# A transformer layer on one core: the softmax reciprocals' round trip through DRAM put ahead of the attention outputs'

## The diff under test

The inversion on VectorE moves from step 3 to step 1 of the iteration. On SyncE the store of the reciprocals moves ahead of the outputs' way back, and the two loads of x move to steps 17 and 22, with the residual x now ahead of the next x. The computation stays as it is.

```diff
                 for step in range(STEPS):
-                    if c is not None and step == 3:
+                    if c is not None and step == 1:
+                        recips_out(c, par)
+                    if c is not None and step == 2:
                         outputs_back(c, par)
-                    if c is not None and step == 5:
-                        recips_out(c, par)
-                    if c is not None and step == 8:
+                    if c is not None and step == 4:
                         recips_back(c, par)
-                    if xn is not None and step == 8:
+                    if xn is not None and step == 22:
                         sp.wait_ge(s_xT, 2 * xn)
                         sp.dma_start(x_in[:, :, :], xv[xn]).then_inc(s_x, 16)
-                    if c is not None and step == 9:
+                    if c is not None and step == 17:
                         if past(c, 1):
                             sp.wait_ge(s_out, 32 * (c - 1))
                         sp.dma_start(x1[par][:, :, :], xv[c]).then_inc(s_res, 16)
...
                         xr = x1[par]
-                        if step == 3:
+                        if step == 1:
                             invert(c)
```

## What the kernel has to compute

```python
# x: (16, 512, 256) float32, 16 heads of 16, FFN 256 -> 1024 -> 1024 -> 256
def attn(x):                       # x is layer-normed
    q, k, v = (split_heads(x @ W + b) for W, b in ((Wq, bq), (Wk, bk), (Wv, bv)))
    att = einsum('bhtd,bhsd->bhts', q, k) / sqrt(16)
    att = softmax(where(causal, att, -inf))
    o = merge_heads(einsum('bhts,bhsd->bhtd', att, v))
    y = o @ Wo + bo
    return (y - mean(y)) * rsqrt(var(y) + eps) * gamma + beta

x = x + attn(layernorm(x))
x = x + ffn(layernorm(x))          # three products with signs +1/-1, relu between
```

## Baseline

| | |
|---|---|
| time, median of 3 runs | 1402.06 us (1401.98 to 1403.14) |
| profiled execution, its span | 1402.33 us, 1400.6 us |
| TensorE busy | 1308.9 us (93%) |
| VectorE busy | 937.5 us (67%) |
| ScalarE busy | 736.3 us (53%) |
| GpSimd busy | 415.0 us (30%) |
| stores outs<-osum, 256 KB, to landing | 2.1 us (median) |
| loads x_in and x (the residual), 512 KB, to landing | 6.3 and 7.3 us (median) |

### One profiled run, no edit

One profiled execution on the slowest core, in us unless ns is written; L12 is line 12 of the kernel. 1 busy time (PEld: TensorE's weight loads), 2 busy tenths in 40 slices (PEclk: granted clock), 3 DMA queues, 4 the chain that ended last, 5 costly groups with the idle time before them and its releaser, 6 DMA issues. The chain is left out here.

```text
span 1400.6 us, 27384 instructions
## 1 busy us (share of the span) xinstructions
PE 1308.9 (93%) x9946; PEld 644.4 (46%) x9946; DVE 937.5 (67%) x1813; ACT 736.3 (53%) x956; POOL 415.0 (30%) x688
## 2 busy tenths in 40 slices
PE   4897789999999999999999999999999998999999
PEld 2333344544545454454545445454545444444554
DVE  6974767767675776767686775867677675844262
ACT  2164365656466565646546564655655563654421
POOL 1331324233232323324232332323233332323110
PEclk9999899999999999999999999999999999999999
DMA  6213021220303122030302213040211203020200
GB/s 181 88 33 114 28 92 42 78 79 24 125 17 108 42 79 78 24 127 17 128 21 88 69 40 110 17 140 17 96 53 73 64 23 117 17 79 16 75 18 15
DMA packets 70358, 92.89 MB, mean 66 GB/s; under 512 B 11244, under 2 KB 41548, under 8 KB 70220
## 3 DMA queue, kind: packets, MB, share of 16 engines
q1 hardware_dynamic: 70220, 91.09, 19.8%
HBM read 36.97 MB, written 25.69 MB: 45 GB/s over the span
## 5 line engine op out<-in xcount | busy, mean ns | idle before, releaser
L588 ACT ACTIVATE probs<-psB,exp_scale 128x1024 f32<-128x1024 f32 x320 | 356.2, 1113 | 274.7 <-PE psB L1152 273.4
L1245 PE MATMUL psC<-h1h,w 128*128 128x512 f16 x992 | 379.6, 383 | 1.6 <-issue 1.6
L1245 PE MATMUL psC<-h1l,w 128*128 128x512 f16 x992 | 377.3, 380 | 0.0
L512 POOL TENSOR_SCALAR_AFFINE_SELECT probs<-probs 128x256 f32<-128x256 f32 (+1 forms) x448 | 196.7, 452 | 405.9 <-ACT probs L588 405.8
L520 POOL TENSOR_SCALAR_AFFINE_SELECT diag<-diag 128x1024 f32<-128x1024 f32 x104 | 113.6, 1093 | 326.9 <-ACT diag L596 326.9
L596 ACT ACTIVATE diag<-psA 128x1024 f32<-128x1024 f32 x104 | 106.6, 1025 | 100.4 <-PE psA L1075 99.7
L1174 PE MATMUL psV<-probs,vv 128*32 128x512 f32 (+3 forms) x2048 | 152.8, 439 | 6.8 <-POOL probs L512 5.5
L1245 PEld LDWEIGHTS psC<-h1h,w 128*128 128x128 f16 x992 | 96.9, 98 | 132.8 <-issue 48.5
L906 DVE SCALAR_TENSOR_TENSOR h1l<-psC,h1h 128x512 f16<-128x512 f32 x124 | 84.1, 688 | 87.9 <-ACT h1h L621 87.1
L1245 PEld LDWEIGHTS psC<-h1l,w 128*128 128x128 f16 x992 | 97.5, 98 | 87.6 <-issue 1.6
L906 DVE SCALAR_TENSOR_TENSOR h2l<-psC,h2h 128x512 f16<-128x512 f32 x124 | 84.9, 684 | 73.0 <-ACT h2h L621 73.0
(11 more groups left out here) (211 smaller groups left out, 1884.3 us busy)
## 6 DMA issues: line engine op xcount, KB each, us to landing
outs<-osum SPq DMA_DIRECT2D x64, 256.0 KB, 2.1
x_in<-in_L_attn_x SPq DMA_DIRECT2D x16, 512.0 KB, 6.3
qS<-qkh SPq DMA_DIRECT2D x32, 256.0 KB
kS<-qkh SPq DMA_DIRECT2D x32, 256.0 KB, 2.9
att<-outs SPq DMA_DIRECT2D x32, 256.0 KB
rsum<-recips SPq DMA_DIRECT2D x32, 256.0 KB
x<-in_L_attn_x SPq DMA_DIRECT2D x16, 512.0 KB, 7.3
out<-x SPq DMA_DIRECT2D x32, 256.0 KB, 2.2
```

Source lines behind the costliest of these rows:

```text
L512: last = pool.affine_select(out=d, in_=d, compare_op=ALU.is_ge, fill=0.0, base=0, pattern=[[0, d.shape[1]], [1, P]], channel_multiplier=-1)
L588: act.activation(probs[:, slot(par, u), :, :], psB[:, :, :], ACT.Exp, scale=exp_scale[:, 0:1]).then_inc(s_exp, 1)
L1245: done = pe.matmul(c_bank(c, m), w1[:, k, m * P:(m + 1) * P], h1[part][:, k, :], start=(k == 0 and part == 0), stop=(k == KF - 1 and part ...
```

## On the chip

The edit saved 1.7% of the run time.

The changed kernel took 1379.88 us (median of 4 runs, 1376.92 to 1383.29) against 1402.60 us beside it: a ratio of 0.9831, with a 95% interval of 0.9809 to 0.9852. That is 22.7 us less.

The account below looks back on a forecast made before the run. TensorE, busy 93% of the span, was taken to bound the kernel. Projection waits removed, 13 us, less some 4 us moving elsewhere, gave 9 to 10 us: 1392.5 us, range 1387 to 1399, with a 0.86 chance of faster.

Parts of the forecast that it names:

- The step numbers of the loads and of the inversion: SyncE and VectorE: x loads still issued right behind the reciprocals, only in swapped order; the inversion does not move.
- The reciprocals were to land in about 3 us: SyncE's queue: without att traffic ahead, the reciprocals' store lands in about 3 us instead of 4.3.
- the way back to start 2.6 us sooner: SyncE's queue: store issued 1.4 us sooner and landing faster, so the reciprocals' way back starts near 691, 2.6 us sooner.
- The rival of a late residual that blocks GpSimd: GpSimd's first add of step 19: late residual costs some fourteen rows about half a microsecond each; 1409 us, slower at 0.05.
- three terms of the sum: TensorE at the projection: nearly all of 8.8 us plus about 2.6 each from two rows, 13 us, less some 4.
- The waits to be won: TensorE's projection, held by the division: 17.7 us in eleven waits, 8.8 of it in the steady stretch; 13 us to go.
- waits that would move elsewhere: Deduction of some 4 us from the 13 us won at the projection, leaving 9 to 10 us.
- One more step: VectorE at the division: it stood 1.29 us there; with the way back 2.6 us sooner that wait goes altogether.

## Review

### Why the prediction was wrong in its size

The cause of the measured outcome is one swap on SyncE's queue: the 32 KB of reciprocals are stored ahead of the 512 KB of outputs instead of behind them. With that swap alone the kernel took 1380.73 us, with only the two loads of x exchanged 1403.00 us, and with all of the change 1379.88 us, against 1402.60 us before (1400.46 us beside the two partial kernels). The direction was foreseen, and so was the mechanism; the gain was forecast at 9 to 10 us and came out at 22.7 us. Most of it is TensorE's wait for the division at the projection, which fell from 23.8 to 7.3 us; some 3 us are the low clock behind such waits.

What held:

- The step numbers of the loads and of the inversion were said to move nothing. They did not: all engines but SyncE run the same order, and the loads still go out within 2.2 us of the reciprocals' way back.
- The reciprocals were to land in about 3 us and the way back to start 2.6 us sooner. The store landed in 1.8 us instead of some 4.5, and the way back started 4.0 us sooner after the inversion (median 2.6 instead of 6.6 us). The Trainium skill, page "DMA: Bandwidth & Descriptors", section "Queues, rings and completion order", says that each DMA engine takes the descriptors of one ring in order. The traces agree: behind 512 KB, 256 KB and none of the outputs the store landed after some 4.5, 3.7 and 1.8 us.
- The rival of a late residual that blocks GpSimd did not come: TensorE's wait for the masked probabilities stayed at 5.5 to 5.6 us.

What failed, three terms of the sum:

- The waits to be won were read from the rows of the matmuls: 17.7 us in eleven waits, 13 us of it to be removed. On those rows 12.4 us went, so that figure was good for what it measured, and it measured too little. The matmuls' ends in the trace are modelled and reach past the next one's start (0.38 us long, one every 0.22 us), so those rows hide 0.16 us of every wait and shorter ones whole. The weight loads of the same projection waited 23.8 us in thirteen places before and 7.3 us in four after, 16.5 us less; counted from each matmul's start to the next one's, the projection won 16.2 us. One steady batch row shows which is nearer: it took 80.55 us against 79.5 us for rows without a wait after the change, with 0.3 us on the matmuls' row, 0.8 us on the weight loads', and 0.8 us counted between the starts.
- 4 us were taken off for waits that would move elsewhere. Next to none did: the next largest of the kind, for the maxima of the scores, was 15.7 us before and 15.8 us after, and counted between starts all matmuls outside the projection and the stretches of low clock lost 0.3 us. The likely reason, which no run tests, is that VectorE came to its own work sooner by as much as TensorE did.
- TensorE's clock was left out. Past the first 180 us, which cost the clock the same in both kernels, the kernel before ran at a granted clock of 0.50 for about 3.4 us behind waits of 1.9, 3.0 and 3.1 us at the projection, 1.71 us lost each time; after, one such stretch was left, and not at the projection. Filling the standstill of two batch rows with idle matmuls took 4.0 us off those two rows, of 7.7 us that the change takes off them; 0.9 us of the 4.0 was a division that came sooner in that execution, the other 3.1 us agree with the 3.4 us of clock. Over the whole kernel the fill gained 1.4 us, with an interval from 0.1 to 7.3 us, so the clock's part rests on the traces.

Put together: 16.5 us of waits and 3.4 us of clock are 19.9 us, against 19.0 us between the two profiled spans; counted between starts it is 16.2 and 2.9 us, less 0.3 us lost elsewhere. The medians differ by 3.7 us more than the spans; the profiled execution after was the slowest of its four, at a mean granted clock of 0.992, the fastest, 6.4 us below it, had 0.995. That the clock makes all of that difference was not shown.

One more step was wrong and did no harm. The way back won 4 us, but the division came only about 1.8 us sooner (median 13.7 to 11.9 us from the inversion), since in one steady row it now takes 9.5 us from the way back's issue to the division instead of 7.0, and VectorE's own work between inversion and division takes 11.8 us in any case. With the store between the two loads of the outputs the way back won only 1.4 us, and the kernel still took 1380.59 us, in the profiled execution in part because the clock fell less often.

### What to carry to other kernels

A small transfer that a round trip hangs on belongs ahead of large ones on the same queue, and it need only be early enough for the consumer's own order: a division 1.3 us sooner did here nearly what 1.8 us did. Take the wait of a TensorE bound kernel from the starts of its matmuls, the rows of its weight loads and the length of whole iterations, not from the idle time before modelled matmuls. A standstill of TensorE like those here is to be counted with the low clock that may follow it, 1.7 us each time.

### What the runs showed of the hardware

The fall of the clock is not the same in each execution, even at the same place. With only the loads exchanged, TensorE stood 3.9 us at the projection of batch row 13, and the end of that wait and the microseconds behind it show 1.00:

```profile
1187.00:1188.00 1.00, 0.00 (x0) 1.00 0.11 35
1188.00:1189.00 1.00, 0.77 (x4) 1.00 0.02 5
1189.00:1190.00 1.00, 1.00 (x6) 1.00 0.07 16
```

In the same trace waits of 2.7 and 2.5 us, in batch rows 5 and 7, left it at 1.00 too. In the run with the idle matmuls a stretch at 0.50 followed a wait of 2.1 us, at 860 us. So the length of the wait alone did not decide; what does stays open here. Over whole spans the time lost to a clock below 1.00 was 13.7 us before, 10.2 us with the whole change, 11.9 us with the store moved up alone, 5.1 us with the store between the two loads and 13.7 us with only the loads exchanged. Over the runs made for the experiments the mean granted clock was 0.989 in the 23 runs of the kernel before and 0.993 in the eight of the two kernels with the store moved up, which at 1400 us is some 6 us of the 20 us between them, an estimate from these two means. That the kernel before spread over 18 us there and over 4 us beside the changed kernel was not explained.

The Trainium skill, page "TensorE: Matmul & The Clock Gate", section "What's actually happening", has the gate at two levels, half and full; the windows that lie wholly in such a stretch agree, with 0.50 and 1.00.
